# A share of the edge sort moved to indirect writes on GpSimd, and a ring of 32 gathered tiles instead of 16

### Which function is being tuned?

```python
# x [50000, 256], src, dst, edge_type_8 [50000]; D = 256, 8 relations
h = relu(layernorm(x))
xt = einsum('ni,rio->rno', h, weight)          # one weight matrix per edge type
messages = xt[edge_type, dst]                  # edge_index = [src, dst]
x = x + relu(segment_sum(messages, src, 50000) + bias)

h = relu(layernorm(x))
h_self, h_neigh = h @ W_self, h @ W_neigh
msg = keep_top_32_of_each_row(h_neigh)[src]
neigh = segment_sum(msg, dst, 50000) / max(deg, 1)[:, None]
x = x + h_self + neigh
```

### What was edited?

Of the 392 columns of the type sort the first 96 leave the loop of one-hot tiles, which then has 74 batches. For them VectorE makes pairs (source + 1, destination + 1) and slot numbers; GpSimd writes the pairs with 96 indirect DMAs of 128 pairs of 8 bytes into a zeroed table `pairs` in HBM; one plain DMA brings the table back after the last, eight transposes turn it, and VectorE merges it with the decoded sums by a maximum. The read-back and the stores behind it on SP's queue wait for all 96 writes. In the second edge layer the ring grows from 16 tiles to 32 (a quarter stays at four tiles, of which there are now eight); its room comes from laying `rows_in` and `h` next to the weights.

```diff
+SHARE = 96
+NBC = (TILES - SHARE) // B
-RING = 16
+RING = 32
-QUARTERS = 4
+QUARTERS = RING // B
...
-        w0 = sb("w0", [P, R, KC, D])
+        bulk = sb("bulk", [P, R * KC * D + 4 * B * D])
+        w0 = bulk[:, 0:R * KC * D].rearrange("p (r c d) -> p r c d", r=R, c=KC)
...
-        ring = view(w0_flat, 0, [RING, D])
+        ring = view(bulk[:, :], 0, [RING, D])
...
+            sp.wait_ge(blank_set, 1)
+            sp.dma_start(pairs.rearrange("(p t) k -> p t k", p=P), blank).then_inc(pairs_blank, 16)
             for k in range(2):
                 sp.dma_start(bias2[:, k, :], ...)
...
+            sp.wait_ge(pairs_put, 16 * SHARE)
+            sp.dma_start(pair_back[0:QP, :, :], pairs.rearrange("(c p r) k -> p c (r k)", c=4, p=QP)
+                         ).then_inc(pairs_back, 16)
             sp.wait_ge(rawf_done, 1)
             store_rows(bucket_rows, bucket_row, SLOTS, rank_rows_stored)
...
+            wait_alone(pool, pairs_blank, 16)
+            wait_alone(pool, pairs_ready, 1)
+            for c in range(SHARE):
+                pool.indirect_dma_start(
+                    out=pairs[:, :], out_offset=bass.IndirectOffsetOnAxis(ap=place_i[:, c:c + 1], axis=0),
+                    in_=pair_of[:, c, :], in_offset=None,
+                ).then_inc(pairs_put, 16)
             pool.wait_ge(agg_set, 32)
...
             slots_of_positions()
+            v.tensor_scalar(pair_of[:, :, 0], tab["src"][:, 0:SHARE], 1.0, None, ALU.add)
+            v.tensor_scalar(pair_of[:, :, 1], tab["dst"][:, 0:SHARE], 1.0, None, ALU.add)
+            v.tensor_scalar(place_i[:, :], pos[:, 0:SHARE], -1.0, None, ALU.add).then_inc(pairs_ready, 1)
...
-            pipeline(dve, NB, (one_hots, 0))
+            pipeline(dve, NBC, (one_hots, 0))
...
             decode(bank[1][:, s], key0[:, s], SLOTS)
+            dve.wait_ge(pairs_turned, 1)
+            link(v.scalar_tensor_tensor(key0[:, s], bank[6][:, s], -1.0, key0[:, s], ALU.add, ALU.max))
             link(v.tensor_scalar_max(from0[:, s], key0[:, s], 0.0))
...
-            pipeline(act, NB, (slot_hots, 0))
+            pipeline(act, NBC, (slot_hots, 0))
...
-            pipeline(pe, NB, (collect, 0))
+            pipeline(pe, NBC, (collect, 0))
+            pe.wait_ge(pairs_back, 16)
+            for k in range(2):
+                for c in range(4):
+                    last = nc.tensor.transpose(bank[5 + k][:, c * QP:(c + 1) * QP],
+                                               pair_back[0:QP, c, :].rearrange("p (r k) -> p k r", k=2)[:, k, :],
+                                               ident[0:QP, 0:QP])
+            last.then_inc(pairs_turned, 1)
```

More of the change, by code:

```diff
@@ L148, in graph_layers @@
     hs = nc.dram_tensor("hs", [NPAD, D], F32).ap()
+    pairs = nc.dram_tensor("pairs", [SLOTS * P, 2], F32).ap()
     key0_rows = nc.dram_tensor("key0_rows", [(SLOTS + 1) * P], U16).ap()
@@ L237, in graph_layers @@
         pos = sb("pos", [P, COLS])
+        place_i = sb("place_i", [P, SHARE], I32)
+        pair_of = sb("pair_of", [P, SHARE, 2])
+        QP = SLOTS // 4
+        pair_back = view(zone_a, 0, [4, P * 2])
+        blank = view(zone_c, 6 * B * D, [SLOTS, 2])
         tot = sb("tot", [P, R])
@@ L256, in two_views @@
             return [view(zone, at + p * words, shape, dt) for p in range(2)]
-        rows_in = two("rows_in", [P, B, D])
-        h = two("h", [P, B, D])
+        rows_in = two_views(bulk[:, :], R * KC * D, [B, D])
+        h = two_views(bulk[:, :], R * KC * D + 2 * B * D, [B, D])
         hT = two("hT", [P, KC, BE])
@@ L288, in graph_layers @@
         work = [view(zone_c, 10 * BD, [B, D]),
-                view(w0[:, :, :, :].rearrange("p r c d -> p (r c d)"), 2 * STEPS1, [B, D])]
+                view(bulk[:, :], 2 * STEPS1, [B, D])]
         one_src = two_views(zone_c, 0, [P, B], F16)
@@ L351, in graph_layers @@
         minus_key = sb("minus_key", [P, STEPS1])
-        w0_flat = w0[:, :, :, :].rearrange("p r c d -> p (r c d)")
-        path_i = view(w0_flat, 0, [1, STEPS1], I32)
+        path_i = view(bulk[:, :], 0, [1, STEPS1], I32)
         place = view(zone_b, 0, [STEPS1 // GROUP, GROUP], I32)
@@ L375, in graph_layers @@
         weights_in = sem("weights_in")
+        blank_set = sem("blank_set")
+        pairs_blank = sem("pairs_blank")
+        pairs_ready = sem("pairs_ready")
+        pairs_put = sem("pairs_put")
+        pairs_back = sem("pairs_back")
+        pairs_turned = sem("pairs_turned")
         own = sem("own")
@@ L635, in _ @@
             nc.gpsimd.memset(raw["dst"][:, last, :], N).then_inc(consts, 1)
+            nc.gpsimd.memset(blank, 0.0).then_inc(blank_set, 1)
             nc.gpsimd.memset(ident[:, :], 0.0)
@@ L850, in one_hots @@
                 wait_from(dve, slot_near, b - 1, b, 2)
-                v.tensor_copy(fields4[p][:, :, :], fields[:, bass.ds(b * B, B), :]).then_inc(fields_done, 1)
+                v.tensor_copy(fields4[p][:, :, :], fields[:, bass.ds(b * B + SHARE, B), :]).then_inc(fields_done, 1)
                 def of(k):
-                    return fields16[:, k - 1, bass.ds(b * B, B)].unsqueeze(1).to_broadcast([P, P, B])
+                    return fields16[:, k - 1, bass.ds(b * B + SHARE, B)].unsqueeze(1).to_broadcast([P, P, B])
                 v.tensor_tensor(one_row[p], iota4[:, :, :], of(SLOT_ROW), ALU.is_equal).then_inc(row_hot, 1)
@@ L863, in one_hots @@
                 v.tensor_tensor(one_dst[p], one_row[p], of(DST_CODE), ALU.mult).then_inc(hot, 1)
-            pipeline(dve, NB, (one_hots, 0))
-            dve.wait_ge(hot_used, NB)
+            pipeline(dve, NBC, (one_hots, 0))
+            dve.wait_ge(hot_used, NBC)
             def decode(coded, to, n):
@@ L883, in _ @@
             decode(bank[0][:, s], key0[:, s], SLOTS)
-            link(v.tensor_scalar(tmp_f[:, s], key0[:, s], 0.0, float(N + CODE), ALU.is_lt, ALU.mult))
+            link(v.scalar_tensor_tensor(key0[:, s], bank[5][:, s], -1.0, key0[:, s], ALU.add, ALU.max))
+            link(v.tensor_scalar(tmp_f[:, s], key0[:, s], 0.0, float(N + 1), ALU.is_lt, ALU.mult))
             link(v.tensor_tensor(key0[:, s], key0[:, s], tmp_f[:, s], ALU.add))
@@ L1427, in collect @@
                     first = isinstance(b, int) and b == 0 and j == 0
-                    final = isinstance(b, int) and b == NB - 1 and j == B - 1
+                    final = isinstance(b, int) and b == NBC - 1 and j == B - 1
                     for k, rows in enumerate((one_src, one_dst)):
```

### Where does the old version spend its time?

One profiled execution on the slowest core, in us unless ns is written; L12 is line 12 of the kernel. 1 busy time (PEld: TensorE's weight loads), 2 busy tenths in 40 slices (PEclk: granted clock), 3 DMA queues, 4 the chain that ended last, 5 costly groups with the idle time before them and its releaser, 6 DMA issues.

```text
span 3431.9 us, 65201 instructions
## 1 busy us (share of the span) xinstructions
PE 2596.2 (76%) x10740; PEld 1668.9 (49%) x10741; DVE 2808.8 (82%) x12128; ACT 2560.1 (75%) x7632; POOL 2438.5 (71%) x1732
## 2 busy tenths in 40 slices
PE   3667967777888888887777777777777757777777
PEld 2336756655666666665333333333333334555554
DVE  7776578887888888886899999999999966666556
ACT  4775567777666666664899999999999946666666
POOL 0006778878888888886888888888888846666554
PEclk9996889989999999999999999999999978888878
DMA  9703556665555555555455455454554447888876
GB/s 365 282 0 68 91 110 128 125 122 108 94 94 94 93 94 93 93 95 93 149 182 187 180 182 184 171 192 175 183 183 175 178 152 243 254 248 253 248 244 212
DMA packets 304528, 550.54 MB, mean 160 GB/s; under 512 B 31673, under 2 KB 200011, under 8 KB 304415
## 3 DMA queue, kind: packets, MB, share of 16 engines
q1 hardware_dynamic: 208798, 392.97, 33.1%
q0 software_dynamic: 95616, 156.31, 24.1%
HBM read 290.48 MB, written 258.68 MB: 160 GB/s over the span
## 4 chain that ended last, share of the span: by engine, by line
DVE 26%; PE 25%; issue 25%; POOL 8%; ACT 7%; DMA 4%; DVEq 2%; another core or an unknown queue 1%; POOLq 0%; ACTq 0%; SPq 0%
PE banks L1615 9%; DVE zone_c L1171 7%; DVE best L1164 7%; DVE w L1171 7%; PE banks L1515 4%; POOL rows_in L660 4%; POOL agg L672 3%; DMA rows_in<-in_x,gidx 3%; PE banks L1456 3%; PE banks L1526 3%; PE banks L1430 2%; PE banks L1503 2%; DVE zone_c L1200 2%; ACT zone_c L1387 1%
## 5 line engine op out<-in xcount | busy, mean ns | idle before, releaser
L1587 PE MATMUL banks<-w,hT 128*128 128x512 f32 x1568 | 763.8, 644 | 248.9 <-ACT hT L1366 248.9
L672 POOL DMA_INDIRECT agg<-msg,sidx x400 | 653.6, 1634 | 144.8 <-issue 122.3
L660 POOL DMA_INDIRECT rows_in<-in_x,gidx x400 | 425.3, 1063 | 391.0 <-DVE gidx L882 258.2
L1587 PEld LDWEIGHTS banks<-w,hT 128*128 128x128 f32 x1568 | 312.5, 204 | 642.4 <-issue 503.6
L1615 PE MATMUL banks<-w,zone_c 128*128 x1568 | 467.2, 454 | 177.3 <-ACT zone_c L1394 60.0
L1200 DVE SCALAR_TENSOR_TENSOR zone_c<-banks,rdeg,zone_c 128x256 f32 x784 | 379.4, 484 | 257.6 <-PE banks L1615 97.5
L739 POOL DMA_INDIRECT w<-hs,gidx x392 | 372.4, 950 | 239.3 <-issue 109.8
L1615 PEld LDWEIGHTS banks<-w,zone_c 128*128 128x128 f32 x1568 | 324.3, 224 | 320.4 <-issue 264.5
L1515 PE MATMUL banks<-w,hT 128*128 x1600 | 448.9, 406 | 20.4 <-issue 19.3
L1526 PE MATMUL banks<-msg,cross 128*128 128x256 f32 x798 | 268.6, 421 | 177.8 <-issue 98.8
L1164 DVE MAX8 best<-zone_c 128x8 f32<-128x256 f32 x980 | 358.2, 484 | 7.7 <-ACT zone_c L1359 7.7
(11 more groups left out here) (238 smaller groups left out, 6192.5 us busy)
## 6 DMA issues: line engine op xcount, KB each, us to landing
out_rows<-zone_c SPq DMA_DIRECT2D x196, 512.0 KB, 2.7
agg<-bias SPq DMA_DIRECT2D x2, 25344.0 KB, 97.5
zone_c<-agg SPq DMA_DIRECT2D x98, 512.0 KB, 6.1
hs<-zone_c SPq DMA_DIRECT2D x98, 512.0 KB, 3.6
zone_c<-out_rows SPq DMA_DIRECT2D x98, 512.0 KB
rows_in<-in_x SPq DMA_DIRECT2D x97, 512.0 KB, 5.3
keyrow<-key_rows SPq DMA_DIRECT2D x100, 160.0 KB
zone_c<-bucket_rows SPq DMA_DIRECT2D x28, 448.0 KB
```

What stands on the lines that cost most here:

```text
L660: pool.indirect_dma_start(out=rows_in[p][:, j, :], out_offset=None, in_=x[:, :], in_offset=bass.IndirectOffsetOnAxis(ap=gidx[p][:, j:j + 1 ...
L672: pool.indirect_dma_start(out=agg[:, :], out_offset=bass.IndirectOffsetOnAxis(ap=sidx[p][:, j:j + 1], axis=0), in_=msg[p][:, j * D:(j + 1) ...
L1587: last = mm(bank[4 + j][:, :], hT[p][:, c, j * P:(j + 1) * P], w1[:, c, :], start=(c == 0), stop=(c == KC - 1))
```

### What were the times without the change?

| | us |
|---|---|
| median of 3 executions | 3429.51 |
| lowest, highest | 3428.2, 3436.87 |
| profiled execution, its own time | 3433.62 |
| profiled execution, span | 3431.9 |
| busy: PE, DVE, ACT, POOL | 2596.2, 2808.8, 2560.1, 2438.5 |
| last matmul of the type sort has been waited for at | 261.26 |
| first gather of the second edge layer at | 2797.40 |

### What did the forecast say?

Both stages were taken to lie wholly on the path, the sort bound by its batch loop and the second edge layer by ring room pacing gathers. 3429.5 - 50 - 100 = 3279 us, range 3245 to 3335.

### Faster or slower?

Change in run time: +2.6%.

| | before | after |
|---|---|---|
| median of 8 executions, us | 3431.39 | 3522.50 |
| ratio of after to before, 95% interval | | 1.026 (1.0249 to 1.0272) |
| profiled span, us | 3431.9 | 3518.2 |
| first gather of the first edge layer at, us | 264.81 | 323.31 |
| from there to the first gather of the second edge layer, us | 2532.6 | 2520.8 |

The kernel became 2.6% slower. Both places that were to gain lost.

The account below looks back on a forecast made before the run.

Parts of the forecast that it names:

- a gain of 50 us: Type sort: net gain of 50 us from moving 96 columns to GpSimd's indirect writes.
- A batch was put at 2.1 to 2.3 us: Type sort: two batches come every 4.24 us, so one batch costs 2.1 to 2.3 us.
- the 24 batches that go: Type sort: the batches removed from the loop are worth about 52 us.
- 207 us forecast: Type sort: the shortened loop ends only near 207 us, after the writes.
- The 96 writes were to need 120 us: Type sort: GpSimd's indirect writes, 1.25 us each, run from near 35 us to near 155 us.
- does nothing there: Type sort: GpSimd was taken as idle, so free to take on 96 indirect writes needing 120 us.
- 2 us left on the path: Type sort: two merges on VectorE and three small operations ahead remain on the path, about 2 us.
- Its rival: Type sort: 8-byte writes queue behind the fill until near 270 us, sort loses 10 us; chance of slower 0.02.
- Room in the ring was taken to pace the gathers: Second edge layer: GpSimd stands 2.5 us after eight gathers; 32 tiles should end this, leaving GpSimd needing 490 us.
- 530 us were forecast: Second edge layer: the stage was to end near 530 us instead of 635 us, a gain of 100 us.
- The DMA engines (0.80 busy) and TensorE (0.76): Second edge layer: close limits, about 508 us of DMA work and 480 us of TensorE plus register loads.
- two gains: Type sort and second edge layer: gains of 50 us and 100 us; chance of faster 0.96.

Follow-up runs that it names:

- the first part of the change alone: Kernel before with 96 columns placed by GpSimd, ring kept at 16 tiles: 3492.9 us against 3443.3 us, ratio 1.0139.
- the ring alone: Kernel before with the ring at 32 tiles, sort as before: 3463.6 us against 3443.3 us, ratio 1.0053.
- four other runs with 16 tiles: Four profiled follow-up runs that kept the ring of 16 tiles; their second edge layer took 643.9 to 648.4 us.

### Why was the prediction wrong?

The forecast was 3279 us; the kernel takes 3522.5 us, 1.026 times the time of the kernel before.

**The main cause of the sort's loss.** Of the 86.3 us that the profiled kernel lost, the sort lost 58.5 us. TensorE's completions reached VectorE up to 41 us late while GpSimd issued its 96 indirect writes one behind the other. In those 122 us only ten batches of the sort ran, where some 55 would have; between 60 and 165 us one took 16 to 23 us instead of 2.2 us. The first edge layer could start at 323.3 us instead of 264.8 us, 58.5 us later, where a gain of 50 us was forecast. What shows it: with the same writes in groups of four, each group waited for until it had landed, the first part of the change alone fell from 3492.9 to 3428.1 us and no batch was late; with the writes moved behind the fill, the late batches moved with them, at a DMA share of 0.02; and with GpSimd even busier with memsets, a batch took 3 to 4 us and none took 20.

**Step by step, the sort.**
- A batch was put at 2.1 to 2.3 us and the 24 batches that go at about 52 us: right. In the run with grouped writes the loop ended near 210 us, with 207 us forecast.
- The 96 writes were to need 120 us at 1.25 us each, from near 35 us to near 155 us: the pace was right. They ran from 42.3 to 164.3 us.
- The step that failed: the writes were taken as work beside the path, on an engine that "does nothing there", with 2 us left on the path. They held up the loop that they ran beside. The forecast looked at GpSimd's time and at DMA bandwidth and asked nothing of the signals between the other engines. Its rival, writes queued behind the fill until near 270 us, did not happen either: the read-back was issued at 165.5 us.

**Step by step, the second edge layer.**
- Room in the ring was taken to pace the gathers, and with 32 tiles the wait for it was to go: this step failed too. GpSimd waited 131 us for room with 32 tiles and 128 us with 16, and the stage took 674.1 us instead of 634.5 (669.3 us with the ring alone), where 530 us were forecast.
- The wait for room was read as the limit; the trace before could also be read the other way round. GpSimd's pause of 2.5 us after eight gathers was the time in which the others caught up. The wait for room is a wait for TensorE's completions too, so room came late because they did, and a larger ring only lets GpSimd run longer before it stops. The first 50 us show it: at an equal number of gathers 22 products instead of 40 (21 with the ring alone, 41 or 42 in four other runs with 16 tiles), and VectorE's 14th product 26 us instead of 7 us after TensorE's matmuls for it. At the pace of the rest before (744 products in 584 us, 0.79 us each) these 18 products are some 14 us of the 39.6 us lost.
- The DMA engines (0.80 busy) and TensorE (0.76) were named as limits that lie close: neither was reached. Over the whole stage the DMA share fell from 0.78 to 0.72 and TensorE's matmuls from 0.74 to 0.68 of the time. VectorE waited 0.2 us for row blocks, so late row blocks are not the cause either.
- How far this is shown: with a pause after every fourth gather all waits for an unnamed releaser vanished (77 us on VectorE and 109 us on ScalarE with the ring alone), and with a memset of 0.95 us there they fell to 45 us on VectorE and the stage from 669 to 654 us. But with a memset of 0.17 us before every gather VectorE's unnamed waits fell to 50 us and the stage still took 672 us, and no variant brought the kernel back to the time before: with landings waited for every eight gathers the stage took 710 us, with every four 871 us. That completions are late beside unbroken runs of gathers, and that the larger ring lengthens them at the start of the stage, is shown; that this accounts for all of the 39.6 us is argued, not shown, and so is the rest of this stage's loss after its first 50 us. The size is uncertain too: the ring alone cost the kernel about 20 us, and the stage took 643.9 to 648.4 us in four other profiled runs with 16 tiles.

**Still open.** Which part of the chip delays the completions; whether it is the unbroken run or the number of DMAs in flight that counts (waiting for landings limits both); whether TensorE's work ends late or only its signal, since the profile models the ends of matmuls (in the sort TensorE had begun its next batch 19 us before VectorE saw the end of the last, which speaks for the signal); what the ring's remaining loss is made of; and some 20 us that the two parts alone don't account for (1.0139 x 1.0053 = 1.0193 against 1.026).

**The chances.** 0.96 for faster rested on two gains that both assumed free engines; the one cost that both shared, long runs of GpSimd's DMAs, had no term in the sum and none in the range.

### What carries over to other kernels?

Before a helper engine gets a long series of indirect DMAs beside a loop of short steps that pass signals from TensorE, try it in groups with a wait for landing between them: here groups of four writes turned +1.4% into -0.6%. And before a buffer is enlarged because the producer waits for room, look at what the others do in that wait: if their bursts of progress fall into the producer's pauses, the room may not be the limit. Where waiting for a landing costs 3 us and the producer is near the bound, as with the gathers, the grouping costs more than it gives.

### What did the runs show of the hardware that was not expected?

- TensorE's completions, seen by VectorE, came up to 41 us late beside an unbroken run of indirect DMAs from GpSimd, and 26 us late beside gathers. In the sort it set in eight to fourteen DMAs after the run began: the writes began at 42.3 us, VectorE started a batch on time at 52.17 us and late at 59.50 us. In the second edge layer the first product of VectorE that is clearly late (2867.59 us, after a wait of 5.1 us) came 24 us after the first gather. Signals of VectorE and ScalarE were prompt in the same stretch.
- Writes of 8 bytes, 128 to a DMA, cost GpSimd 0.96 us each, what a gather of 1 KB rows costs it (0.95 us). A group of four landed 6.3 to 6.6 us after the last one's issue beside the fill and 1.9 us after it without.
- Memsets on GpSimd made a pair of VectorE's 16-bit operations take 2.03 instead of 0.55 us and cost the sort some 35 us; indirect DMAs did not lengthen these operations.
